# One product of TensorE less in the tail, one addition on VectorE more

## The chip, the core and the metric

The kernel runs on one core of a Trainium2 chip. The metric is the time of one execution on the device in microseconds (us), as the median of several runs. The core has five engines that run beside each other and wait for one another through semaphores: TensorE (PE in the rows, its weight loads PEld), VectorE (DVE), ScalarE (ACT), GpSimd (POOL) and SyncE (SP), which here issues the transfers of the DMA engines.

## The reference

A batch of B = 512 rows with D = 12500 features goes through a factorization machine and a small dense network:

```python
x_reg = input_data @ W_lin.T + b_lin
emb = input_data @ factors                                   # 12500 x 16
sum_squared = jnp.square(emb.sum(axis=1))
squared_sum = (jnp.square(input_data) @ jnp.square(factors)).sum(axis=1)
h = jax.nn.relu(emb @ W1.T + b1)                             # 128
h = jax.nn.relu(h @ W2.T + b2)                               # 64
x = x_reg + 0.5 * (sum_squared - squared_sum)[:, None] + h @ W3.T + b3
x = 0.5 + jax.nn.sigmoid(x) * 5.0
```

The part that the change concerns is squared_sum. It is one weighted sum over the features: the square of each feature, times the sum of the squares of its 16 factors.

## The kernel before

The features are cut into 98 chunks of 128, which lie on the partitions; the 512 rows of the batch lie along the free dimension. The chunks are read once from memory, in float32, 26.6 MB in all. Two chunks come first, then 23 groups of four chunks in a loop of four laps, and at the end four single chunks, called ends, of which the last has 84 features. SyncE issues the transfers in a fixed order through a ring of three buffers: the groups, then the four ends (tile xe), then the parameters of the dense layers (par), and last the store of the output.

In the loop, TensorE multiplies each chunk by its 17 weights (16 factors and the linear weight) and adds into the bank emb. ScalarE and VectorE square the chunk (tile sq), VectorE makes the weight -0.5 times the sum of the squared factors (tiles fsq and gz), and TensorE adds the weighted squares into the same bank. Four chunks at a time use the four column groups of TensorE.

After the loop comes the tail. Here the batch is cut into four quarters of 128, and row_product does one product of four matmuls, one for each quarter and each column group. All sums that end in the output are added up in one bank, fin. The order of TensorE's work in the tail is written out by hand: the ends' embeddings (end_products), the fold of emb into whole, the squares of three chunks of the last group into fin (group_squares), the first dense layer into h1 (line 415), the sums of the embedding, the square products of the group's fourth chunk, the third end's square product, the second dense layer in four calls (second_layer, line 377, each waiting for the relu of its quarter of h1), and then into fin the square product of the first and second end together, that of the fourth end, the square of the sum (s2), and the product with W3.

The squares of the ends are made so. GpSimd makes the weight of each end (ge) early. VectorE writes the first end's weighted squares into part 0 and the third end's into part 2. ScalarE squares the second end into sqe 1, and VectorE scales it and adds part 0, which gives part 1 (all three by the helper scaled, line 298). So TensorE needs one product for part 2 and one for part 1, both with a column of ones as weights. Behind part 1 in VectorE's order come the relu of two quarters of h1 (line 310; ScalarE does the other two at line 260), line (line 314), s2 (line 317), the relu of half of h2 (line 319; ScalarE does the other half at line 263) and y (line 321). The wait for part_done before part 1 counts VectorE's own writes; third_scaled tells TensorE that part 2 is there, ends_added that part 1 is.

Of the kernel before, what the change touches and what calls it, by code (L numbers as in the profile page):

```python
# [7 lines left out]
ALU = mybir.AluOpType  # L8
# [3 lines left out]
P = 128  # L12
B = 512
# [28 lines left out]
ENDS = 4  # L42
# [18 lines left out]
C_ONE = C_PAIR + TILES  # L61
# [11 lines left out]
def build(nc, first, second, pairs, singles, ends, params, out):  # L73
    with ExitStack() as ctx:
        def sb(name, shape, dt=F32):
            return ctx.enter_context(nc.sbuf_tensor(name, shape, dt))

        def psum(name, shape):
            return ctx.enter_context(nc.psum_tensor(name, shape, F32))

        def sem(name):
            return ctx.enter_context(nc.semaphore(name))
# [5 lines left out]
        xe = sb("xe", [P, ENDS, B])  # L88

        sqe = sb("sqe", [P, ENDS, B])  # L90

        part = sb("part", [P, ENDS - 1, B])
        sq = sb("sq", [P, 2, XW])
        fsq = sb("fsq", [P, 2, GROUP * E])

# [5 lines left out]
        par = sb("par", [P, C_ALL])  # L101
# [14 lines left out]
        fin = psum("fin", [P, B])  # L116
# [19 lines left out]
        end_squared = sem("end_squared")  # L136
        part_done = sem("part_done")
        ends_added = sem("ends_added")
        third_scaled = sem("third_scaled")
        groups_copied = sem("groups_copied")  # L140
        whole_copied = sem("whole_copied")
        h1_done = sem("h1_done")
# [16 lines left out]
        def slot_row(g, a, b):  # L159
            return pair_row(g // 2, g % 2 * ROW + a, g % 2 * ROW + b)  # L160

        def factors(row):
            return row.rearrange("p (c k) -> p c k", k=W)[:, :, 0:E]
# [3 lines left out]
        def quarter(q):  # L167
            return slice(q * BLOCK, (q + 1) * BLOCK)
# [6 lines left out]
        def h1_quarter(q):  # L175
            return h1[:, q * B:q * B + BLOCK]
# [4 lines left out]
        def couple(k):  # L181
            return slice(k * BLOCK, (k + 1) * BLOCK)
# [5 lines left out]
        @block.sync  # L188
        def _(sp):
            sp.dma_start(slot_row(0, ROW - FIRST, ROW), first).then_inc(loaded[0], 16)  # L190
            sp.dma_start(xw[:, END_W - ROW:END_W + EXTRA], second).then_inc(second_loaded[0], 16)  # L191
            for n in range(1, PAIRS):
                r = n % RING
                if n >= RING:
                    used = 2 * (n - RING + 1)
                    sp.wait_ge(embedded, used)
                    sp.wait_ge(act_squared, used + 1)
                    sp.wait_ge(dve_squared, used + 1)
                k = n - (PAIRS - SINGLE_PAIRS)
                if k < 0:  # L200
                    sp.dma_start(pair_row(r, 0, PAIR), pairs[n - 1]).then_inc(loaded[r], 16)  # L201
                else:
                    sp.dma_start(pair_row(r, 0, ROW), singles[2 * k]).then_inc(loaded[r], 16)  # L203
                    sp.dma_start(pair_row(r, ROW, PAIR), singles[2 * k + 1]).then_inc(second_loaded[k + 1], 16)
            for t, rows in enumerate(END_ROWS):
                sp.dma_start(xe[0:rows, t, :], ends[t, 0:rows, :]).then_inc(end_loaded[t], 16)
            sp.dma_start(par[:, :], params).then_inc(par_loaded, 16)
            sp.wait_ge(y_done, 1)
            sp.dma_start(out.rearrange("(q b) -> q b", b=BLOCK), y[::QUAD, :]).then_inc(stored, 16)
            sp.wait_ge(stored, 16)  # L210
# [56 lines left out]
        @block.vector  # L267
        def _(dve):
            def factor_squares(dst, f):
                return nc.vector.scalar_tensor_tensor(out=dst, in0=f, scalar=-0.5, in1=f, op0=ALU.mult, op1=ALU.mult)  # L270

            nc.vector.memset(zeros[:, :], 0.0).then_inc(inits_set, 1)
            nc.vector.memset(pick[:, :], 0.0).then_inc(pick_cleared, 1)
            nc.vector.memset(ones[:, :], 1.0).then_inc(inits_set, 1)
            dve.wait_ge(pick_cleared, 1)
            nc.vector.memset(pick[:, ONE_LIN:ONE + 1], 1.0).then_inc(inits_set, 1)  # L276
            nc.vector.memset(sq[:, 1, 0:SHARE], 0.0).then_inc(act_squared, 1)  # L277

            dve.wait_ge(rest_zeroed, 1)
            dve.wait_ge(g_done, 1)  # L280
            dve.wait_ge(dve_squared, 1)
            with dve.Fori(0, LAPS) as lap:
                for g in range(2 * RING):
                    if g % 2 == 0:
                        dve.wait_ge(loaded[g // 2], (lap + 1) * 16)
                    else:
                        dve.wait_ge(seconds, lap * RING + g // 2 + 1)
                    dve.wait_ge(squares_used, lap * 2 * RING + g + 1)  # L288
                    slot = fsq[:, g % 2, :].rearrange("p (c k) -> p c k", k=E)
                    factor_squares(slot, factors(slot_row(g, XW, ROW))).then_inc(fsq_done, 1)  # L290
                    dve.wait_ge(fsq_done, lap * 2 * RING + g + 1)
                    sums_at = gz[:, g % 2, :].rearrange("p (c k) -> p c k", k=ROWS)[:, :, W]
                    nc.vector.tensor_reduce(sums_at, slot, AX_X, ALU.add).then_inc(g_done, 1)  # L293
                    x = slot_row(g, SHARE, XW)
                    nc.vector.tensor_tensor(sq[:, g % 2, SHARE:XW], x, x, ALU.mult).then_inc(dve_squared, 1)  # L295

            def scaled(out, a, t, b, op):
                return nc.vector.scalar_tensor_tensor(out=out, in0=a, scalar=ge[:, t:t + 1], in1=b, op0=ALU.mult, op1=op)  # L298

            dve.wait_ge(end_g, 1)  # L300
            dve.wait_ge(end_loaded[0], 16)
            scaled(part[:, 0, :], xe[:, 0, :], 0, xe[:, 0, :], ALU.mult).then_inc(part_done, 1)
            dve.wait_ge(end_loaded[2], 16)
            scaled(part[:, 2, :], xe[:, 2, :], 2, xe[:, 2, :], ALU.mult).then_inc(third_scaled, 1)
            dve.wait_ge(end_squared, 1)
            dve.wait_ge(part_done, 1)
            scaled(part[:, 1, :], sqe[:, 1, :], 1, part[:, 0, :], ALU.add).then_inc(ends_added, 1)
            dve.wait_ge(h1_done, 1)
            for q in (0, 2):
                nc.vector.tensor_scalar(h1_sb[:, quarter(q)], h1_quarter(q), 0.0, None, ALU.max).then_inc(h1_relu[q], 1)  # L310

            dve.wait_ge(par_loaded, 16)
            dve.wait_ge(sums_done, 1)
            nc.vector.tensor_scalar(line[:, :], sums[:, 0:BLOCK], par[:, C_A:C_A + 1], par[:, C_B:C_B + 1],
                                    ALU.mult, ALU.add).then_inc(line_done, 1)
            dve.wait_ge(line_done, 1)
            nc.vector.tensor_tensor(s2[:, :], sums[:, 0:BLOCK], line[:, :], ALU.mult).then_inc(s2_done, 1)
            dve.wait_ge(h2_done, 4)
            nc.vector.tensor_scalar(h2_sb[:, couple(1)], h2_bank[1][:, 0:BLOCK], b2, 0.0, ALU.add, ALU.max).then_inc(h2_relu, 1)
            dve.wait_ge(sig_done, 1)  # L320
            nc.vector.tensor_scalar(y[:, :], sig[:, :], 5.0, 0.5, ALU.mult, ALU.add).then_inc(y_done, 1)  # L321

        @block.tensor
        def _(pe):
            def add(acc, weights, data):
                return nc.tensor.matmul(acc, weights, data, start=False, stop=True, skip_group_check=True)  # L326
# [38 lines left out]
            def row_product(acc, weights, data, width=1):  # L365

                for q in range(TILES):
                    last = add(acc[QUAD * q:QUAD * q + width, 0:BLOCK], weights(q), data(q))
                return last

            def quarters(t):
                return lambda q: t[:, quarter(q)]
# [14 lines left out]
            def group_squares(c):  # L387
                row_product(fin, lambda q: squares_weights(1, c)[:, W:ROWS],
                            lambda q: sq[:, 1, c * B + q * BLOCK:c * B + (q + 1) * BLOCK])
# [28 lines left out]
            row_product(sums, lambda q: par[:, C_SUMS + 2 * q:C_SUMS + 2 * q + 2], lambda q: whole_sb[:, :],  # L418
                        2).then_inc(sums_done, 1)
            group_squares(3)  # L420
            pe.wait_ge(third_scaled, 1)
            row_product(fin, lambda q: par[:, C_ONE:C_ONE + 1], quarters(part[:, 2, :]))
            for q in range(TILES):
                second_layer(q)
            pe.wait_ge(ends_added, 1)
            row_product(fin, lambda q: par[:, C_ONE:C_ONE + 1], quarters(part[:, 1, :]))
            pe.wait_ge(end_g, 1)
            pe.wait_ge(end_squared, 2)
            row_product(fin, lambda q: ge[0:END_ROWS[3], 3:4], quarters(sqe[0:END_ROWS[3], 3, :]))
# [62 lines left out]
```

## Time and profile before

| what | us |
|---|---|
| median of 3 runs | 73.60 |
| the three runs | 73.58, 73.60, 74.09 |
| the profiled execution | 73.73 |
| its span, first to last instruction | 71.9 |
| mean granted TensorE clock in it | 1.000 |

The span is what the rows show; 73.73 - 71.9 = 1.8 us of the profiled execution lie around it. Times in the rows are counted from the start of the span. In a timeline row the first number is the start, the second the time from the first start to the last end of the merged instructions, and the brackets tell how long the engine had been idle and what ended that.

### The profile page before, as it was taken

Reading aid. Unit: us, or ns where it says so; the run is one execution under the profiler, and the core shown is the slowest. Engines: PE = TensorE matmul, PEld = TensorE weight load, DVE = VectorE, ACT = ScalarE, POOL = GpSimd, SP = SyncE. Lnnn points to the kernel's source line nnn. Section 1 sums busy time; section 2 is a strip of 40 time slices with the busy share of each in tenths; the row PEclk is TensorE's granted clock in tenths of the full one; section 3 lists DMA queues with packets and bytes.
Section 4 is the critical chain, followed back from the end, with each engine's and each line's share of the span. In section 5 each row is a group of like instructions: output and inputs, shape, how many; then the busy total and the mean of one; then the engine's idle time right before and its main releaser. Section 6 shows DMA issues by size and latency. Waiting matters only on the chain.

```text
span 71.9 us, 1557 instructions
## 1 busy us (share of the span) xinstructions
PE 53.8 (75%) x531; PEld 13.5 (19%) x531; DVE 36.4 (51%) x86; ACT 34.0 (47%) x34; POOL 4.2 (6%) x14
## 2 busy tenths in 40 slices
PE   0799942795796775957967957957859999669950
PEld 0211200120200210301201202102003320035820
DVE  4651702923905807609419239058079474299530
ACT  6251602914906708509319139057079374277430
POOL 7400830000000000000000000000000000000000
PEclk9999999999999999999999999999999999999999
DMA  1999999999999999999999999999999999990000
GB/s 17 348 404 445 442 433 433 414 433 424 442 433 433 424 424 433 424 442 433 424 433 433 405 433 442 442 405 433 395 409 438 409 424 428 379 362 21 0 0 1
DMA packets 2843, 26.61 MB, mean 370 GB/s; under 512 B 322, under 2 KB 454, under 8 KB 1050
## 3 DMA queue, kind: packets, MB, share of 16 engines
q1 hardware_dynamic: 2842, 26.60, 88.2%
q8 instruction: 1, 0.02, 0.1%
HBM read 26.59 MB, written 0.00 MB: 370 GB/s over the span
## 4 chain that ended last, share of the span: by engine, by line
DMA 69%; PE 16%; DVE 6%; issue 2%; SPq 2%; ACT 0%; DVEq 0%; POOLq 0%
DMA xw<-pairs 53%; DMA xw<-singles 16%; PE emb L326 10%; DVE sq L295 4%; PE fin L326 3%; PE sums L326 3%; DVE fsq L270 1%; PE h L415 1%; SPq L201 1%; SPq L191 1%; SPq L190 1%; SPq L203 0%; ACT sig L265 0%; DVEq L288 0%; DVE y L321 0%
## 5 line engine op out<-in xcount | busy, mean ns | idle before, releaser
L248 ACT ACTIVATE sq<-xw 128x1280 f32<-128x1280 f32 x24 | 29.5, 1265 | 32.5 <-DMA xw<-pairs 24.7
L326 PE MATMUL emb<-xw 128*17 128x512 f32 x192 | 26.1, 614 | 8.6 <-DMA xw<-pairs 7.9
L326 PE MATMUL emb<-sq,gz 128*18 128x512 f32 x192 | 26.7, 627 | 5.1 <-DVE sq L295 4.7
L295 DVE TENSOR_TENSOR sq<-xw 128x768 f32<-128x768 f32 x24 | 22.8, 949 | 0.0
L270 DVE SCALAR_TENSOR_TENSOR fsq<-xw 128x64 f32<-128x64 f32 x24 | 5.3, 223 | 29.8 <-DMA xw<-pairs 23.3
L326 PEld LDWEIGHTS emb<-xw 128*17 128x17 f32 x192 | 4.8, 98 | 27.8 <-DMA xw<-pairs 16.2
L326 PEld LDWEIGHTS emb<-sq,gz 128*18 128x18 f32 x192 | 4.9, 98 | 24.0 <-ACT sq L248 20.9
L293 DVE TENSOR_REDUCE gz<-fsq 128x4 f32<-128x64 f32 x24 | 5.3, 222 | 0.8
L329 PE MATMUL sums<-zeros 32*128 32x256 bf16 x1 | 0.4, 388 | 1.8 <-DVE pick L276 1.8
L225 POOL TENSOR_TENSOR fsqe<-fsqe 128x32 f32<-128x32 f32 (+3 forms) x4 | 1.6, 407 | 0.3
L238 ACT ACT_TABLE_LOAD x1 | 1.3, 1283 | 0.7 <-PEq L485 0.7
L298 DVE SCALAR_TENSOR_TENSOR part<-xe,ge 128x512 f32<-128x512 f32 x2 | 1.4, 748 | 0.0
L326 PE MATMUL sums<-xe,xw 128*17 128x128 f32 (+1 forms) x32 | 1.4, 275 | 0.0
L326 PE MATMUL fin<-sq,gz 128*1 128x128 f32 x32 | 1.2, 272 | 0.0
L277 DVE MEMSET sq<- 128x1280 f32 x1 | 1.1, 1125 | 0.2 <-issue 0.2
L214 POOL MEMSET xw<- 128x1024 f32 x1 | 1.0, 951 | 0.3 <-POOLq L485 0.3
L326 PEld LDWEIGHTS sums<-xe,xw 128*17 128x17 f32 (+1 forms) x32 | 0.7, 96 | 1.0 <-issue 0.6
L310 DVE TENSOR_SCALAR h_sb<-h 128x128 f32<-128x128 f32 x2 | 0.5, 285 | 0.7 <-PE h L415 0.7
L326 PEld LDWEIGHTS fin<-sq,gz 128*1 128x1 f32 x32 | 0.8, 84 | 0.0
L298 DVE SCALAR_TENSOR_TENSOR part<-sqe,ge,part 128x512 f32<-128x512 f32 x1 | 0.8, 751 | 0.1
L326 PE MATMUL fin<-part,par 128*1 128x128 f32 x16 | 0.8, 273 | 0.0
L251 ACT COPY emb_sb<-emb 128x512 f32<-128x512 f32 x1 | 0.6, 585 | 0.4 <-PE emb L326 0.4
(46 smaller groups left out, 13.6 us busy)
## 6 DMA issues: line engine op xcount, KB each, us to landing
xw<-pairs SPq DMA_DIRECT2D x9, 2116.0 KB, 11.6
xw<-singles SPq DMA_DIRECT2D x4, 1058.0 KB, 10.3
xw<-second SPq DMA_DIRECT2D x1, 1108.0 KB, 5.8
xe<-ends SPq DMA_DIRECT2D x3, 256.0 KB, 11.7
xw<-first SPq DMA_DIRECT2D x1, 546.0 KB, 3.5
xe<-ends SPq DMA_DIRECT2D x1, 168.0 KB
par<-params SPq DMA_DIRECT2D x1, 105.0 KB, 12.0
out<-y SPq DMA_DIRECT2D x1, 2.0 KB
```

Of the source, the lines that this page charges most:

```text
L190: sp.dma_start(slot_row(0, ROW - FIRST, ROW), first).then_inc(loaded[0], 16)
L191: sp.dma_start(xw[:, END_W - ROW:END_W + EXTRA], second).then_inc(second_loaded[0], 16)
L214: nc.gpsimd.memset(slot_row(0, 0, XW - HEAD * B), 0.0).then_inc(rest_zeroed, 1)
L225: nc.gpsimd.tensor_tensor(fsqe[:, :, 0:half], fsqe[:, :, 0:half], fsqe[:, :, half:2 * half], ALU.add).then_inc(end_fsq, 1)
L238: nc.scalar.activation(warm[:, :], nc.const_aps.tensor(0.0, (P, 1), F32), ACT.Sigmoid)
L248: nc.scalar.activation(sq[:, g % 2, 0:SHARE], slot_row(g, 0, SHARE), ACT.Square).then_inc(act_squared, 1)
L270: return nc.vector.scalar_tensor_tensor(out=dst, in0=f, scalar=-0.5, in1=f, op0=ALU.mult, op1=ALU.mult)
L277: nc.vector.memset(sq[:, 1, 0:SHARE], 0.0).then_inc(act_squared, 1)
L293: nc.vector.tensor_reduce(sums_at, slot, AX_X, ALU.add).then_inc(g_done, 1)
L295: nc.vector.tensor_tensor(sq[:, g % 2, SHARE:XW], x, x, ALU.mult).then_inc(dve_squared, 1)
L298: return nc.vector.scalar_tensor_tensor(out=out, in0=a, scalar=ge[:, t:t + 1], in1=b, op0=ALU.mult, op1=op)
L326: return nc.tensor.matmul(acc, weights, data, start=False, stop=True, skip_group_check=True)
```

## The change

The third end's weighted squares no longer go to fin by a product of their own. VectorE adds them to the sum of the first two: part gets a fourth slot, and a tensor_tensor writes part 1 + part 2 into part 3. It waits until part_done is 3, which means that all three parts are written. TensorE's one remaining product reads part 3. The semaphore third_scaled and TensorE's wait for it are gone.

```diff
-        part = sb("part", [P, ENDS - 1, B])
+        part = sb("part", [P, ENDS, B])
...
-        third_scaled = sem("third_scaled")
...
             dve.wait_ge(end_loaded[2], 16)
-            scaled(part[:, 2, :], xe[:, 2, :], 2, xe[:, 2, :], ALU.mult).then_inc(third_scaled, 1)
+            scaled(part[:, 2, :], xe[:, 2, :], 2, xe[:, 2, :], ALU.mult).then_inc(part_done, 1)
             dve.wait_ge(end_squared, 1)
             dve.wait_ge(part_done, 1)
-            scaled(part[:, 1, :], sqe[:, 1, :], 1, part[:, 0, :], ALU.add).then_inc(ends_added, 1)
+            scaled(part[:, 1, :], sqe[:, 1, :], 1, part[:, 0, :], ALU.add).then_inc(part_done, 1)
+            dve.wait_ge(part_done, 3)
+            nc.vector.tensor_tensor(part[:, 3, :], part[:, 1, :], part[:, 2, :], ALU.add).then_inc(ends_added, 1)
             dve.wait_ge(h1_done, 1)
...
             group_squares(3)
-            pe.wait_ge(third_scaled, 1)
-            row_product(fin, lambda q: par[:, C_ONE:C_ONE + 1], quarters(part[:, 2, :]))
             for q in range(TILES):
                 second_layer(q)
             pe.wait_ge(ends_added, 1)
-            row_product(fin, lambda q: par[:, C_ONE:C_ONE + 1], quarters(part[:, 1, :]))
+            row_product(fin, lambda q: par[:, C_ONE:C_ONE + 1], quarters(part[:, 3, :]))
```

## Rows read from the trace of the kernel before

**Rows 1.** The page: span, busy shares, DMA over 40 slices, the chain by engine.

```profile
span 71.9 us, 1557 instructions
...
PE 53.8 (75%) x531; PEld 13.5 (19%) x531; DVE 36.4 (51%) x86; ACT 34.0 (47%) x34; POOL 4.2 (6%) x14
...
DMA  1999999999999999999999999999999999990000
...
DMA 69%; PE 16%; DVE 6%; issue 2%; SPq 2%; ACT 0%; DVEq 0%; POOLq 0%
```

**Rows 2.** The chain of waits from 55 us on: start, length, what.

```profile
51.35 11.45 DMA xw<-singles
...
63.52 1.05 PE emb L326 x8
...
68.37 0.94 PE fin L326 x32
...
69.65 0.23 DVE y L321
```

**Rows 3.** Timeline of TensorE in the tail: start, length, line, operation, tiles.

```profile
66.67 0.50 PE L415 MATMUL h<-whole_sb,par 32*128 32x128 f32 x8
...
67.32 0.40 PE L326 MATMUL fin<-sq,gz 128*1 128x128 f32 x8
67.54 0.40 PE L326 MATMUL fin<-part,par 128*1 128x128 f32 x8
67.75 0.40 PE L377 MATMUL h<-h_sb,par 128*32 128x128 f32 x8
67.97 0.40 PE L377 MATMUL emb<-h_sb,par 128*32 128x128 f32 x8
68.19 0.40 PE L326 MATMUL fin<-part,par 128*1 128x128 f32 x8
...
68.63 0.40 PE L326 MATMUL fin<-s,par 128*1 128x128 f32 x8
68.87 0.40 PE L326 MATMUL fin<-h_sb,par 128*1 128x128 f32 x8
```

**Rows 4.** Timeline of VectorE in the tail.

```profile
65.78 0.75 DVE L298 SCALAR_TENSOR_TENSOR part<-sqe,ge,part 128x512 f32<-128x512 f32 x1
...
67.64 0.41 DVE L314 TENSOR_SCALAR line<-sums,par 128x128 f32<-128x128 f32 x1
68.09 0.29 DVE L317 TENSOR_TENSOR s<-sums,line 128x128 f32<-128x128 f32 x1
68.47 0.35 DVE L319 TENSOR_SCALAR h_sb<-emb,par 128x128 f32<-128x128 f32 x1
```

**Rows 5.** Timelines of short windows: the relus of h1, one by one.

```profile
67.24 0.29 DVE L310 TENSOR_SCALAR h_sb<-h 128x128 f32<-128x128 f32 x1 [0.70 <-PE h L415]
...
67.41 0.27 ACT L260 ACTIVATE h_sb<-h 128x128 f32<-128x128 f32 x1
67.44 0.28 DVE L310 TENSOR_SCALAR h_sb<-h 128x128 f32<-128x128 f32 x1
```

**Rows 6.** VectorE's groups by shape from 63.3 us: busy us, mean ns, idle.

```profile
L295 DVE TENSOR_TENSOR sq<-xw 128x768 f32<-128x768 f32 x1 | 0.9, 947 | 0.0
L298 DVE SCALAR_TENSOR_TENSOR part<-sqe,ge,part 128x512 f32<-128x512 f32 x1 | 0.8, 751 | 0.1
...
L317 DVE TENSOR_TENSOR s<-sums,line 128x128 f32<-128x128 f32 x1 | 0.3, 291 | 0.0
```

**Rows 7.** Timeline of ScalarE in the tail.

```profile
66.15 0.27 ACT L255 COPY whole_sb<-sums 128x128 f32<-128x128 f32 x1 [0.40 <-PE sums L326]
...
68.31 0.37 ACT L263 ACTIVATE h_sb<-h,par 128x128 f32<-128x128 f32 x1 [0.63 <-PE h L377]
```

**Rows 8.** The page's groups: ScalarE's squares in the loop, with their idle time.

```profile
L248 ACT ACTIVATE sq<-xw 128x1280 f32<-128x1280 f32 x24 | 29.5, 1265 | 32.5 <-DMA xw<-pairs 24.7
```

## The prediction

> **What bounds the kernel now.** I read the page first, then the chain of waits, then the timeline of each engine over the last 8 us. The page says that the 16 DMA engines are full for nine tenths of the 71.9 us span and that DMA holds 69% of the chain [rows 1]. The change touches nothing there. The chain then says where the DMA stops deciding: its last transfer on the chain ends at 62.80 us (51.35 + 11.45), TensorE takes over at 63.52, and from there to the last VectorE instruction at 69.65 almost every piece is TensorE's [rows 2]. So there is a tail of some 7 us in which a removed matmul can count, and the change lies inside it. The question is how much of a removed product reaches the end of that tail, and what VectorE, which gets one instruction more, does in the meantime.
>
> The timeline of TensorE shows what a product of this kind costs. From 67.32 on the starts of the row products stand 0.22 us apart (67.32, 67.54, 67.75, 67.97, 68.19), each group of eight records lasting 0.40, with the next overlapping it [rows 3]. So TensorE runs without a gap through fin's fourth group product, the third chunk's product (the one that goes), the two halves of the second dense layer and the summed chunks' product. Two further products follow at the same step; the last of all, from h2, would then be due at 68.63 + 0.22 = 68.85 and starts at 68.87. It waits for VectorE's relu of h2, which starts at 68.47, lasts 0.35 and ends at 68.82 [rows 3, 4]. The reader is to see that two strings run side by side and end within 0.02 us of each other: TensorE's queue of products, and TensorE's second layer followed by VectorE's relu. A gain must shorten both.
>
> **The change part by part.** *The product removed.* Four matmuls, eight records, one step of 0.22 us in TensorE's queue: the second layer could be issued at 67.54, where the third chunk's product starts now, in place of 67.75 [rows 3]. But it needs the relu of h1. VectorE's relu of the first quarter starts at 67.24 and takes 0.29, so it ends at 67.53; of the third quarter, it starts at 67.44 and takes 0.28, so it ends at 67.72; ScalarE's second one runs 67.41 to 67.68 [rows 5]. A finished VectorE relu reaches TensorE 0.05 us later: h2's ends at 68.82, the last product starts at 68.87 [rows 3, 4]. So the first half of the second layer starts at 67.58, where now it starts at 67.75, and the second half at 67.80 (67.58 + 0.22, later than 67.72 + 0.05 = 67.77), where now it starts at 67.97. Of the 0.22 us, 0.04 goes into a new short wait for the first relu.
>
> *The relu of h2 behind it.* Now the second half starts at 67.97 and lasts 0.40, so it ends at 68.37, and VectorE starts 0.10 later, at 68.47 [rows 3, 4]. With the second half at 67.80 this becomes 67.80 + 0.40 + 0.10 = 68.30. But VectorE must also be free: its step before, s2, starts at 68.09, lasts 0.29 and ends at 68.38 [rows 4]. Whether the relu can start at 68.30 or must wait for 68.38 depends on overlap of neighbouring VectorE instructions. The rows show overlap where the second does not read what the first writes: the second relu of h1 starts at 67.44 while the first ends at 67.53, and line starts at 67.64 while the second relu ends at 67.72 [rows 4, 5], 0.08 to 0.09 in both. Where it does read it, there is a gap instead: line ends at 68.05 and s2, which waits for it, starts at 68.09 [rows 4]. The relu of h2 doesn't read s2, so I take 68.30, with 68.42 (68.38 + 0.04) as the other end. Its end moves from 68.82 to 68.65 (other end 68.77), and the last product from 68.87 to 68.70 (68.82). ScalarE's half of that relu starts at 68.31 and ends at 68.68 now [rows 7]; it hangs on the first half of the second layer and moves forward with it.
>
> TensorE's own string arrives in time: second half 67.80, summed product 68.02, fourth chunk's 68.24, s2's product 68.46 (s2 is there at 68.38 + 0.05 = 68.43), last product 68.68. So the last product gains 0.05 to 0.17 us, and everything behind it (sigmoid, y, the store) moves by the same.
>
> *The add.* One tensor_tensor of 128x512 f32 on VectorE, behind the scaled sum that starts at 65.78, lasts 0.75 and ends at 66.53 [rows 4]. No row has this shape. The same operation takes 947 ns for 768 columns and 291 ns for 128 [rows 6]; on the straight line between them 512 columns take 291 + 384 x 656 / 640 = 685 ns. From above the bound is 947 ns, from below 631 (947 x 512 / 768), and the nearest neighbour, scalar_tensor_tensor at the same 128x512, takes 751 [rows 6]; I take 0.69. It reads what the instruction before it writes, so it starts with the gap of 0.04: 66.57 to 67.26. What is queued behind it is the first relu of h1, then the whole string of VectorE: second relu, line, s2, relu of h2. The first relu starts at 67.24, after 0.70 us of idle time for h1 [rows 5]. That idle time is the cover. By the overlap above the relu can start at 67.26 - 0.08 = 67.18, which is before 67.24, so the add costs nothing; at 751 ns the same sum gives 67.24, still nothing; without overlap, 0.02 to 0.08. I allow 0.02. If the cover were gone each 0.1 us by which the add ends later would delay the whole VectorE string by 0.1.
>
> A page speaks against an added instruction here: the Trainium skill, "VectorE: DVE Perf Modes", "The DRAIN you can't avoid", says that the next VectorE operation does not start until the pipe of the one before it is empty, and advises fewer operations. Taken strictly that would leave no overlap; the rows at 67.44 and 67.64 contradict it for independent neighbours [rows 4, 5], and the page itself adds that an operation that is not held starts earlier.
>
> *The rest.* The wait for third_scaled goes; its signal came long before TensorE asked, so nothing is saved. The wait for ends_added is met at 67.26 + 0.05 = 67.31, and TensorE asks at 68.02: 0.7 us of slack. The wait for part_done 3 is the gap of 0.04 already counted, and covers the third chunk's scaling too, which comes earlier in the queue. part grows by 2 KB a partition and the tiles behind it move; in the loop ScalarE's squares alone sit idle 24.7 us for DMA [rows 8], which hides any small effect there, and I cost it at nothing.
>
> **The sum.** 0.17 gained at the last product, less 0.02 for the add: 0.15 us. The profiled execution took 73.73, of which 71.9 is the span; it becomes 73.58. The median of the runs is 73.60, 0.13 under it, so I forecast a median of 73.45.
>
> **The rivals.** *VectorE takes over.* If the relu of h2 can't start before s2 is done, the last product starts at 68.82: the gain is 0.05 and the median 73.55. For it: s2 would be done only 0.08 us after the relu's data, so nothing is to spare. Against: the two overlaps shown.
>
> *A wait takes the product's place.* TensorE now meets finished relus; afterwards it stands waiting for them. If such a wait costs 0.2 us and not 0.05, the second layer starts no earlier than now and the median stays 73.60. For it: the copy of whole ends at 66.42 (66.15 + 0.27) and the h1 product behind it starts only at 66.67, 0.25 later [rows 3, 7]. Against: that product uses weights of another shape (32x128), and the step from h2's relu, which has the shapes of the case at hand, took 0.05. This is also the case in which the change doesn't do what it says, with the product gone and the time still there.
>
> *The add pushes VectorE's string back (slower).* At the upper price, 0.95 us, and without overlap, the add ends at 67.52 and the first relu starts at 67.56, 0.32 late. Then the second relu starts at 67.76, line at 67.96, s2 at 68.41 and is done at 68.70, the relu of h2 runs from 68.62 to 68.97 and the last product starts at 69.02, 0.15 later than now: 73.75. It decides once VectorE's string is later by more than 0.17, the gain found above: without overlap that needs an add ending after 67.37, that is 0.80 us long; with overlap 0.88. For it: the cover is thin, 0.06. Against: both neighbours in rows 6 stay under 0.76.
>
> *No overlap on VectorE (slower too).* If no VectorE instruction started before the one ahead of it had ended, the first relu of h1 would start at 67.26, the second at 67.55, line at 67.83, s2 at 68.28, the relu of h2 at 68.57, ending at 68.92, and the last product at 68.97: 0.10 later, 73.70. The two overlaps of today speak against it [rows 4, 5]. This is what the page on the DRAIN, read strictly, would give.
>
> **How the numbers follow.** Forecast (73.40 to 73.50) 0.62; VectorE takes over (73.55) 0.16; a wait in place of the product (73.60) 0.14; the string pushed back (73.75) 0.06; no overlap (73.70) 0.02. All of them lie within 0.4% of the median before, and 1% (0.74 us) is about what a measurement of this kernel can tell from no change. The runs before and the profiled one, 73.58, 73.60, 73.73 and 74.09, let a median of three shift by some 0.13. The range goes from the whole product gained, 73.60 - 0.22 - 0.13 = 73.25, to the slower case and that shift, 73.75 + 0.13 = 73.88. Faster by over 1%: no case reaches it, 0.02 for what the tail does not show. Slower by over 1%: 0.04, since a disturbed run such as 74.09 lies on that side. Within 1%: 0.94.
>
> **What would show it.** Right: in the changed kernel the add lasts 0.63 to 0.75, the first relu of h1 still starts 0.07 after the h1 product, the second layer starts some 0.04 after a product of fin with a short wait for VectorE ahead of it, s2 and the relu of h2 overlap, and from the h1 product's start to the last product's start it takes 2.05 (now 68.87 - 66.67 = 2.20). Wrong: an idle of 0.2 us ahead of the second layer, a relu of h2 after s2's end, or an add that ends behind the first relu's due time. The forecast as a whole fails if the DMA stream itself moves, which nothing in the change should make it do.

## The result and the profile after

The changed kernel takes 73.83 us in the median of 22 runs (73.64 to 74.12), against 73.69 us for the kernel before in the 22 runs beside it. The ratio is 1.0024, with a 95% interval of 1.0013 to 1.0035. It is slower by some 0.16 us, where I had forecast 0.15 us less.

The first thing to compare is not a row of the tail but two lengths for each run: its time, and its span from the first to the last instruction. The span of each run is given to 0.1 us, so means of many runs are taken; those of the kernel before are the 29 runs beside the first experiments, since the 22 runs beside the changed kernel are on record without their spans (their mean time is 73.69 too):

| kernel | runs | mean time | mean span | mean of time minus span |
|---|---|---|---|---|
| before | 29 | 73.69 | 71.89 | 1.80 (1.74 to 1.84) |
| changed | 22 | 73.85 | 71.79 | 2.06 (1.98 to 2.12) |

The span has become shorter by 0.10 us, in the direction of the forecast. What lies around it has become longer by 0.26 us, and the two ranges of that column do not meet (in a later set of 27 runs of the kernel before a single one reached 2.02). No row of the span can show this. The profile below is that of one execution of 73.99 us.

The page of the changed kernel: its span, the chain by engine, and the group of the new instruction (busy us, mean ns, idle).

```profile
span 72.0 us, 1542 instructions
...
DMA 71%; PE 14%; DVE 6%; SPq 4%; issue 2%; ACT 0%; DVEq 0%
...
L309 DVE TENSOR_TENSOR part<-part 128x512 f32<-128x512 f32 x1 | 0.7, 693 | 0.0
```

The add takes 0.69 us, the value that I had taken. There are 15 instructions fewer: eight matmul records and eight weight loads go, one VectorE instruction comes. The timeline of the changed kernel's tail, all engines, without the lines that the text does not use:

```profile
65.36 0.75 DVE L298 SCALAR_TENSOR_TENSOR part<-xe,ge 128x512 f32<-128x512 f32 x1 [0.21 <-DMA xe<-ends]
...
66.03 0.75 DVE L298 SCALAR_TENSOR_TENSOR part<-sqe,ge,part 128x512 f32<-128x512 f32 x1
...
66.81 0.69 DVE L309 TENSOR_TENSOR part<-part 128x512 f32<-128x512 f32 x1
...
66.82 0.50 PE L417 MATMUL h<-whole_sb,par 32*128 32x128 f32 x8
...
67.39 0.45 ACT L260 ACTIVATE h_sb<-h 128x128 f32<-128x128 f32 x2 [0.30 <-PE h L417]
67.42 0.48 DVE L312 TENSOR_SCALAR h_sb<-h 128x128 f32<-128x128 f32 x2
67.47 0.40 PE L328 MATMUL fin<-sq,gz 128*1 128x128 f32 x8
67.75 0.16 PEld L379 LDWEIGHTS h<-h_sb,par 128*32 128x32 f32 x8 [0.18 <-DVE h_sb L312]
67.76 0.43 PE L379 MATMUL h<-h_sb,par 128*32 128x128 f32 x8
67.82 0.40 DVE L316 TENSOR_SCALAR line<-sums,par 128x128 f32<-128x128 f32 x1
...
68.00 0.40 PE L379 MATMUL emb<-h_sb,par 128*32 128x128 f32 x8
...
68.25 0.29 DVE L319 TENSOR_TENSOR s<-sums,line 128x128 f32<-128x128 f32 x1
...
68.50 0.35 DVE L321 TENSOR_SCALAR h_sb<-emb,par 128x128 f32<-128x128 f32 x1
...
68.90 0.40 PE L328 MATMUL fin<-h_sb,par 128*1 128x128 f32 x8
```

It is read from the start of the h1 product, 66.82, since the transfers ahead of it end a little earlier or later in every execution. The last product starts 2.08 us after it; before, it was 2.20 [rows 3]. So the tail gains 0.12 in this execution. The second layer starts at +0.94 in place of +1.08, TensorE now waits for VectorE's relu ahead of it (the bracket at 67.75), and the relu of h2 starts at 68.50, before s2 ends at 68.54. The add ends at 67.50, and VectorE's relu of h1 starts at 67.42, 0.08 before that end and 0.03 after ScalarE's, which got the same signal. So the add outlasted its cover by 0.03.

### The profile page after: what moved, and what is told of

The parts are those of the page before. It is cut to its first block, busy times and chain, and to the rows that moved or that the text cites. A ratio compares the mean times of both kernels' runs of the same rounds, so it can differ in the third digit from the quotient of the medians.

```text
span 72.0 us, 1542 instructions
## 1 busy us (share of the span) xinstructions
PE 53.6 (75%) x523; PEld 13.4 (19%) x523; DVE 36.9 (51%) x87; ACT 34.0 (47%) x34; POOL 4.2 (6%) x14
## 4 chain that ended last, share of the span: by engine, by line
DMA 71%; PE 14%; DVE 6%; SPq 4%; issue 2%; ACT 0%; DVEq 0%
DMA xw<-pairs 53%; DMA xe<-ends 17%; PE emb L328 8%; DVE sq L295 4%; PE fin L328 3%; PE sums L328 2%; SPq L206 1%; DVE fsq L270 1%; PE h L417 1%; SPq L201 1%; SPq L204 1%; SPq L191 1%; SPq L190 1%; SPq L203 0%; PE h L379 0%
## 5 line engine op out<-in xcount | busy, mean ns | idle before, releaser
L217 POOL MEMSET sq<- 128x768 f32 x1 | 0.7, 737 | 0.0
L309 DVE TENSOR_TENSOR part<-part 128x512 f32<-128x512 f32 x1 | 0.7, 693 | 0.0
```

## The experiments

Two questions were open: where the 0.26 us around the span come from, and how much the tail really gains. Each kernel was compared with runs of the kernel before on the same chip.

**The larger tile.** Part grows and moves the tiles behind it.

```diff
-        part = sb("part", [P, ENDS - 1, B])
+        part = sb("part", [P, ENDS, B])
```

> The kernel before with the larger tile part (four slots, the fourth unused), nothing else. Theory layout (the tiles behind part moved by 2 KB and that costs the 0.24%): ratio about 1.0024 against the kernel before, some 0.15 to 0.2 us slower. Theory tail (the add lengthens VectorE's string in executions in which the third end lands late) and theory outside (the code of the changed kernel costs time outside the span or ahead of the tail): ratio 1.000, within 0.1%.

Measured: 0.9997 (0.9982 to 1.0011), 1.80 us around the span. The layout costs nothing.

**The sum in place.** The changed kernel, with the sum written over part 0 and part at its old size.

```diff
-        part = sb("part", [P, ENDS, B])
+        part = sb("part", [P, ENDS - 1, B])
...
-            nc.vector.tensor_tensor(part[:, 3, :], part[:, 1, :], part[:, 2, :], ALU.add)...
+            nc.vector.tensor_tensor(part[:, 0, :], part[:, 1, :], part[:, 2, :], ALU.add)...
...
-            row_product(fin, lambda q: par[:, C_ONE:C_ONE + 1], quarters(part[:, 3, :]))
+            row_product(fin, lambda q: par[:, C_ONE:C_ONE + 1], quarters(part[:, 0, :]))
```

> The changed kernel with the sum written over part 0, so that part keeps three slots and no tile moves. Theory layout: the gain of the tail remains alone, ratio 0.998 to 0.999 against the kernel before. Theories tail and outside: as the changed kernel, ratio 1.002 to 1.003.

Measured: 1.0021 (1.0005 to 1.0038), 2.09 around the span. The layout theory has fallen from both sides. The timeline of this kernel shows the add with less cover than before:

```profile
64.18 1.05 PE L328 MATMUL emb<-xw 128*17 128x512 f32 x8 [0.67 <-POOLq L234]
...
66.44 0.75 DVE L298 SCALAR_TENSOR_TENSOR part<-sqe,ge,part 128x512 f32<-128x512 f32 x1
...
67.16 0.50 PE L417 MATMUL h<-whole_sb,par 32*128 32x128 f32 x8
67.22 0.69 DVE L309 TENSOR_TENSOR part<-part 128x512 f32<-128x512 f32 x1
...
67.73 0.45 ACT L260 ACTIVATE h_sb<-h 128x128 f32<-128x128 f32 x2 [0.30 <-PE h L417]
...
67.83 0.48 DVE L312 TENSOR_SCALAR h_sb<-h 128x128 f32<-128x128 f32 x2
```

Here the scaled sum starts 0.72 before the h1 product, where in the profile of the kernel before it started 0.89 before it [rows 3, 4]. So the add ends at 67.91, and VectorE's relu starts 0.10 after ScalarE's. From the h1 product to the last product it takes 2.15: the gain is 0.05.

**The product alone.** The kernel before without the third end's product and TensorE's wait for it. The third end's squares are then missing from the output.

```diff
-            pe.wait_ge(third_scaled, 1)
-            row_product(fin, lambda q: par[:, C_ONE:C_ONE + 1], quarters(part[:, 2, :]))
```

> The kernel before without TensorE's product of the third end and its wait; VectorE still scales the third end, nothing is added, so the third end's squares are missing from the output. Theory tail: the removal gains what I forecast, 0.12 to 0.17 us, ratio 0.998. Theory layout: the same, 0.998. Theory outside, if TensorE's shorter code is the cause: 1.002 or more, with the time lying outside the tail.

Measured: 0.9987 (0.9969 to 1.0004), 1.79 around the span, 2.07 from the h1 product to the last product. TensorE's shorter code is not the cause, and the removed product is worth 0.13 us in the tail. The timeline:

```profile
66.47 0.50 PE L415 MATMUL h<-whole_sb,par 32*128 32x128 f32 x8
...
67.05 0.49 DVE L310 TENSOR_SCALAR h_sb<-h 128x128 f32<-128x128 f32 x2 [0.64 <-PE h L415]
67.13 0.40 PE L326 MATMUL fin<-sq,gz 128*1 128x128 f32 x8
67.39 0.43 PE L377 MATMUL h<-h_sb,par 128*32 128x128 f32 x8
...
67.63 0.40 PE L377 MATMUL emb<-h_sb,par 128*32 128x128 f32 x8
...
68.54 0.40 PE L326 MATMUL fin<-h_sb,par 128*1 128x128 f32 x8
```

**The add alone.** Both products stay; the add's result is read by nobody, but TensorE waits for it before the second product.

```diff
-            scaled(part[:, 1, :], ...).then_inc(ends_added, 1)
+            scaled(part[:, 1, :], ...).then_inc(part_done, 1)
+            dve.wait_ge(third_scaled, 1)
+            dve.wait_ge(part_done, 2)
+            nc.vector.tensor_tensor(part[:, 0, :], part[:, 1, :], part[:, 2, :], ALU.add).then_inc(ends_added, 1)
```

> The kernel before with the add on VectorE (written over part 0, read by nobody), while TensorE keeps both products and waits for the add before the second. Theory tail: VectorE's relu of h1 waits for the add where the third end lands late; 0.03 to 0.2 us slower, ratio 1.001 to 1.003. Theory layout: 1.000. Theory outside: 1.000 if the removed product's code is the cause, 1.002 if VectorE's added code is.

Measured: 1.0108 (1.007 to 1.0145) over six runs, far more than any theory said. From the h1 product to the last it takes 2.23, only 0.03 more than before. Around the span it is 2.16 to 2.35 in five runs (mean 2.25) and 3.16 in one, which nothing here explains. Its span has two instructions more than that of the kernel before, 1559 in place of 1557; I take the second to be one of its two waits. The traffic of the DMA engines from 71.8 us on, in 40 slices of 0.08 us, shows something that stands behind the last instruction of the span:

```profile
DMA  0000000000000700000000000000000000000000
...
DMA packets 1, 0.02 MB, mean 5 GB/s; under 512 B 0, under 2 KB 0, under 8 KB 0
...
q8 instruction: 1, 0.02, 1.9%
```

That is a fetch of code (the queue is named instruction), 0.02 MB at 72.84, when the 71.8 us of the span were over by 1.0 us. In the profile of the kernel before the same stretch has no packet. (Every kernel has one such packet near the start of the tail, about 1.7 to 1.9 us after the last embedding product of the loop starts.) From here on the theory was that the time around the span depends on VectorE's code.

**One more instruction on VectorE, or four.** Memsets of one column of an unused tile, at the start of the kernel before; the tail is untouched.

```diff
+        spare = sb("spare", [P, 8])
...
             nc.vector.memset(zeros[:, :], 0.0).then_inc(inits_set, 1)
+            nc.vector.memset(spare[:, 0:1], 0.0)
```

> The kernel before with one more VectorE instruction at the start, a memset of one column of an unused tile; the tail is untouched. Theory length (the time lies outside the span, and comes with the length of VectorE's program, wherever the added instruction stands): span as before, 71.9, time minus span 2.05 where the kernel before has 1.80, ratio 1.003. Theory add (what lies outside comes with the addition itself, late in the tail): time minus span 1.80, ratio 1.000.

> As dve_plus1 with four such memsets. Theory length, by instruction: time minus span grows with each, 1.80 + 4 x 0.25 = 2.8, ratio 1.014. Theory length, by a step (a block of code that has to be fetched once the program is longer than some limit): 2.1 to 2.5 as the runs with one and two more instructions have, ratio 1.003 to 1.009. Theory add: 1.80, ratio 1.000 to 1.001.

Measured with one: 1.0042 (1.0018 to 1.0066), 2.08 around the span, the span at 71.94. So an idle memset in the first microseconds costs as much around the span as the add in the tail. Measured with four: 1.0021 (0.9989 to 1.0052), but that ratio carries one long span of 72.8; around the span it is 1.82. The expected growth by instruction has failed, and so has the step: four cost 0.03 where one costs 0.29 (the kernel before has 1.79 beside both).

**One more instruction on GpSimd.** The same memset, on another engine.

```diff
+        spare = sb("spare", [P, 8])
...
+            nc.gpsimd.memset(spare[:, 0:1], 0.0)
             pool.wait_ge(second_loaded[0], 16)
```

> The kernel before with one more memset of one column on GpSimd, behind its other memsets and ahead of the work on the ends. Theory length, of VectorE's program alone: 1.80 outside, ratio 1.000. Theory length of any program, or of the sum of all: 2.05 outside, ratio 1.003. Theory add: 1.000.

Measured: 1.0003 (0.9978 to 1.0029), 1.79 around the span. One more instruction on GpSimd does not do what one more on VectorE does.

**The changed kernel with one memset moved away.**

```diff
+            nc.gpsimd.memset(zeros[:, :], 0.0).then_inc(inits_set, 1)
...
-            nc.vector.memset(zeros[:, :], 0.0).then_inc(inits_set, 1)
```

> The changed kernel with one memset (tile zeros) moved from VectorE to the front of GpSimd, so that VectorE's program is as long as that of the kernel before. Theory length: time minus span back at 1.80, the span keeps the gain of 0.10 that the changed kernel shows, ratio 0.9985. Theory add: 2.05 outside, ratio 1.002 as the changed kernel.

Measured: 0.9991 (0.9971 to 1.0010), 1.80 around the span. The add is there, and the 0.26 us are gone. The tail takes 2.15 here, as in the run with the sum in place.

**Two, three, and the changed kernel with three.** The same memsets.

> The kernel before with two unused VectorE memsets at the start. Theory position: as the run with the addition alone, whose VectorE program is longer by two, 2.15 to 2.35 outside, ratio 1.006, and a 16 KB packet of code about 1 us behind the last instruction of the span. Rival (that run's 2.25 came from its two products and their waits): 2.05 to 2.10 as with one more, ratio 1.003 to 1.004.

> The same with three memsets. Theory position: either still dear, 2.1 or more, or already free as four are, 1.80; by parity of the count (one dear, four free) 2.05. The run places the edge and decides nothing else.

> The changed kernel with three more VectorE memsets of one column at the start, so that VectorE's program has four instructions more than that of the kernel before, as dve_plus4. Theory position (what lies outside the span depends on where VectorE's program ends: dear one or two instructions later, free four later): time minus span 1.80 to 1.82, span 71.80, ratio 0.998 to 1.000, so faster than the changed kernel by 0.2 us although it does more. Theory add (the addition itself causes it): 2.05 and 1.002.

Measured: two more, 1.0060 (1.0042 to 1.0077) with 2.17 around the span; three more, 1.0077 (1.0047 to 1.0106) over four runs with 2.21; the changed kernel with three more, 0.9988 (0.9965 to 1.0011) with 1.81. In neither of the first two did the profile hold a packet of code behind the span, and the profiles of the three kernels with one more hold none either; that part of the expectation failed. Put together, by the number of VectorE instructions more than in the kernel before:

| more on VectorE | kernels | mean of time minus span |
|---|---|---|
| 0 | before (three sets), larger tile, product alone, GpSimd memset, memset moved, add on GpSimd (below) | 1.79 to 1.80 |
| 1 | changed, in place, one memset | 2.06, 2.09, 2.08 |
| 2 | two memsets; add alone | 2.17; 2.40 (2.25 without its run of 3.16) |
| 3 | three memsets | 2.21 |
| 4 | four memsets; changed with three | 1.82; 1.81 |

It is neither the work of the instruction nor where it stands, but the number of them, and not in one direction. More than four, and the other engines, were not run.

**The add on GpSimd.** A version that keeps VectorE as it was.

```diff
-            dve.wait_ge(part_done, 3)
-            nc.vector.tensor_tensor(part[:, 3, :], part[:, 1, :], part[:, 2, :], ALU.add).then_inc(ends_added, 1)
...
+            pool.wait_ge(part_done, 3)
+            nc.gpsimd.tensor_tensor(part[:, 3, :], part[:, 1, :], part[:, 2, :], ALU.add).then_inc(ends_added, 1)
```

> The changed kernel with the addition on GpSimd, which has been idle in the tail; VectorE's program and string are as in the kernel before. From GpSimd's own rows (tensor_tensor of 4 columns 203 ns, of 64 columns 304) I estimate 1.0 to 1.1 us for 512 columns; it may start once part 1 is done, 0.0 to 0.15 us before the h1 product starts, and TensorE asks for it 1.38 us after that start. Theory position with the cover of VectorE's string restored: time minus span 1.80, from the h1 product to the last product 2.07, as without any addition, ratio 0.998. If GpSimd takes 0.3 us more than estimated, TensorE waits and the ratio is 1.000 or more.

Measured: 0.9980 (0.9967 to 0.9993), median 73.52 against 73.66, 1.80 around the span. It beats the kernel before and, by the two ratios (0.9980 against 1.0024), the changed one, which was not run beside it. The timeline of its tail:

```profile
66.47 0.50 PE L417 MATMUL h<-whole_sb,par 32*128 32x128 f32 x8
66.53 1.27 POOL L236 TENSOR_TENSOR part<-part 128x512 f32<-128x512 f32 x1 [57.00 <-DVE part L300]
...
67.04 0.45 ACT L262 ACTIVATE h_sb<-h 128x128 f32<-128x128 f32 x2 [0.30 <-PE h L417]
67.04 0.49 DVE L312 TENSOR_SCALAR h_sb<-h 128x128 f32<-128x128 f32 x2 [0.60 <-PE h L417]
...
67.63 0.40 PE L379 MATMUL emb<-h_sb,par 128*32 128x128 f32 x8
...
67.86 0.40 PE L328 MATMUL fin<-part,par 128*1 128x128 f32 x8
...
68.53 0.40 PE L328 MATMUL fin<-h_sb,par 128*1 128x128 f32 x8
```

GpSimd takes 1.27 us, not the 1.0 to 1.1 of my estimate, and is done at 67.80, 0.06 before TensorE's product. That product was due at 67.85 (67.63 + 0.22), so the sum comes with nothing to spare. VectorE's relu again starts with ScalarE's, and the tail takes 2.06.

How much the tail gains can be read from the mean spans, each against that of the kernel before. The span is shorter by 0.13 us without the add and by 0.17 with the add on GpSimd. With the add on VectorE it is shorter by 0.10 (changed), 0.04 (in place), 0.02 (memset moved) and 0.07 (three more memsets).

## Why the prediction was wrong

**The step that failed** is in the sum: the profiled execution "took 73.73, of which 71.9 is the span; it becomes 73.58". It carried the 1.83 us around the span over unchanged. The runs show 1.80 before and 2.06 after, and the experiments show that one more VectorE instruction does this, an idle memset at the start as well as the add. This 0.26 outweighs what the span gains, and it turns the sign. With the 0.26 taken out (memset moved, or three added) the same tail gives ratios of 0.9991 and 0.9988, and their intervals contain both 1 and the forecast's ratio, 73.45 / 73.60 = 0.998. None of my rivals had this mechanism. The one that ended slower (VectorE's string pushed back, 73.75) came near the measured time for a reason that the rows do not bear out: the last product starts earlier after the h1 product than before, not later.

**The product removed** was right: the second layer due at +0.91 after the h1 product (67.58 - 66.67), measured +0.92 without the add. Its two halves then stand 0.24 apart (67.39, 67.63), not 0.22, and the last product comes 0.13 earlier, not 0.17.

**The add's length** was right, 0.69. **Its cover** was mis-sized, a second and smaller fault. I allowed 0.02 for it; the relu of h1 came 0.03 late in the changed kernel's profile and 0.10 late with the sum in place. The cover had been read from one execution, in which the scaled sum started 0.89 us before the h1 product. In the profiles of nine of the thirteen other kernels it starts 0.71 to 0.74 before, in the other four 0.78 to 0.87. In the execution of before the h1 product started 3.15 us after the loop's last embedding product, in those nine 2.98 to 3.00; so what I took for cover was mostly a late h1 product. A further row of before shows what made it late: TensorE's weight load of the last end waited 0.24 us for the end's transfer. None of those nine shows such a wait at this load.

```profile
65.67 0.13 PEld L326 LDWEIGHTS sums<-xe,xw 84*17 84x17 f32 x8 [0.24 <-DMA xe<-ends]
```

So without the 0.26 the forecast of 0.15 would still have been too high for the kernels with the add on VectorE, by their mean spans. In the rival with the string pushed back there is also a slip: with overlap the add would have to last 0.92 us, not 0.88 (67.24 + 0.17 + 0.08 - 66.57); it bears on nothing here.

**VectorE's overlap** was right: the relu of h2 starts before s2 ends, and the relu of h1 0.08 before the add ends. The strict reading of the Trainium skill, "VectorE: DVE Perf Modes", "The DRAIN you can't avoid", is not what these runs show for neighbours of which the second does not read what the first writes. **A wait in the product's place**: it exists. The weight load waits 0.18 us by its bracket, but the product behind 67.47 was due only at 67.69 and starts at 67.76, so it costs 0.07, and 0.04 was counted; the other 0.03 is the late relu (without the add the product due at 67.35 starts at 67.39). The relu reaches TensorE 0.05 after its end, as I took it (67.42 + 0.28 = 67.70, then 67.75). **The larger tile** costs nothing, as said.

What stays open is why one, two or three more VectorE instructions cost 0.26 to 0.41 us and four next to nothing, and whether the time lies ahead of the first instruction or behind the last. One profile showed a fetch of 0.02 MB of code 1.0 us behind the span, which would fit a block of code that is asked for only when the kernel is over; the profiles of the five other kernels with one, two or three more show none. So the dependence on the number of instructions is shown, and the fetch is only argued. The Trainium skill, "Runtime: NRT & Kernel Launch", "Instruction fetch mechanics", says that code is refilled in blocks of 16 KiB, and that crossing a block's edge is mostly hidden. The packets of 0.02 MB agree with the block; nothing here shows that VectorE's code ends at such an edge.

## What to carry to other kernels

Where a change is worth tenths of a microsecond, compare time minus span first. If it moved, the rows of the tail do not explain it, and kernels with idle instructions added or moved away tell whether the work of an instruction costs the time or only its presence in the program. A cover read from one execution is only as good as the transfer that ended ahead of it; look at several executions, counted from the event that both strings wait for. Work that only one later product needs can go to an engine that has nothing queued behind it, if it is done by the time that product is due.

## What I had not expected of the hardware

The time around the span went 1.80, 2.08, 2.17, 2.21 and 1.82 us for zero to four more VectorE instructions, while one more on GpSimd and 16 fewer records on TensorE left it at 1.79. GpSimd's addition of 128x512 f32 took 1.27 us where VectorE's took 0.69.
